# VectorE and ScalarE operations of an attention unit exchanged, and its output projections issued three units late

**Profile.** One profiled execution on the slowest core, in us unless ns is written; L12 is line 12 of the kernel. 1 busy time (PEld: TensorE's weight loads), 2 busy tenths in 40 slices (PEclk: granted clock), 3 DMA queues, 4 the chain that ended last, 5 costly groups with the idle time before them and its releaser, 6 DMA issues.

```text
span 171.5 us, 2654 instructions; the slowest of 8 cores (169.1 to 171.5 us)
## 1 busy us (share of the span) xinstructions
PE 155.1 (90%) x762; PEld 117.2 (68%) x762; DVE 128.0 (75%) x341; ACT 94.6 (55%) x309; POOL 84.0 (49%) x85
## 2 busy tenths in 40 slices
PE   7569799989859999999999999999999998599993
PEld 7444646768448867875885687679668775488872
DVE  2399076448999499979979997996999699873222
ACT  2015201175866677866867677578667767763110
POOL 1020211055348843884586389538648853891110
PEclk9969879999987999999999999999999999969999
DMA  4899970029951645174518426471500600000001
GB/s 98 221 322 321 325 275 13 6 47 261 371 239 63 204 166 199 46 249 137 231 31 338 155 94 174 195 245 31 216 2 4 204 40 0 0 4 0 0 0 61
DMA packets 5165, 23.95 MB, mean 140 GB/s; under 512 B 704, under 2 KB 1088, under 8 KB 3104
## 3 DMA queue, kind: packets, MB, share of 16 engines
q1 hardware_dynamic: 4752, 23.07, 39.6%
q10 hardware_dynamic: 400, 0.72, 1.8%
HBM read 23.53 MB, written 0.26 MB: 139 GB/s over the span
## 4 chain that ended last, share of the span: by engine, by line
PE 46%; DVE 28%; issue 10%; POOL 6%; DMA 4%; ACT 4%; DVEq 1%; POOLq 0%
PE bank L332 14%; DVE mix L858 6%; PE bank L318 4%; DMA x<-xs_dram 4%; PE bank L454 4%; PE bank L450 3%; PE bank L391 3%; DVE vmix L837 3%; POOL wo_lo L919 3%; PE bank L261 3%; DVE sc L817 2%; PE bank L441 2%; DVE linm L847 2%; PE bank L379 2%; DVE nmax_k L745 1%
## 5 line engine op out<-in xcount | busy, mean ns | idle before, releaser
L919 POOL TENSOR_TENSOR wo_lo<-wo_raw,wo_hi 128x512 fp32r<-128x512 f32 x32 | 41.0, 1294 | 4.2 <-ACT wo_hi L502 3.4
L318 PE MATMUL bank<-wq_raw,xT 128*128 128x512 f32 x64 | 30.2, 594 | 0.0
L332 PE MATMUL bank<-wkv_raw,xT 128*128 128x256 f32 x128 | 30.1, 379 | 0.0
L332 PEld LDWEIGHTS bank<-wkv_raw,xT 128*128 128x128 f32 x128 | 23.2, 190 | 3.0 <-issue 0.5
L897 POOL TENSOR_TENSOR rc_q<-rc_q,rs_q 128x512 f32<-128x512 f32 x8 | 11.4, 1423 | 25.8 <-DVE rs_q L737 25.8
L502 ACT ACTIVATE wo_hi<-wo_raw 128x512 fp32r<-128x512 f32 x32 | 19.8, 625 | 0.0
L858 DVE SCALAR_TENSOR_TENSOR mix<-sc,srec,linm 128x128 f32<-128x128 f32 x32 | 16.2, 564 | 1.7 <-DVE linm L847 1.6
L352 PE MATMUL bank<-wo_hi,o_r 128*128 128x512 f32 x32 | 16.8, 525 | 0.0
L318 PEld LDWEIGHTS bank<-wq_raw,xT 128*128 128x128 f32 x64 | 10.9, 190 | 7.9 <-issue 7.6
L605 ACT ACTIVATE sc<-sc,scmin 128x128 f32<-128x128 f32 x32 | 12.5, 391 | 5.2 <-DVE scmin L817 5.2
L817 DVE CUSTOM_DVE_ANT_0 sc<-bank,cst 128x128 f32<-128x128 f32 x32 | 7.5, 287 | 8.7 <-PE bank L391 8.7
(11 more groups left out here) (118 smaller groups left out, 341.6 us busy)
## 6 DMA issues: line engine op xcount, KB each, us to landing
wq_raw<-wq_dram SPq DMA_DIRECT2D x8, 1024.0 KB, 5.8
wo_raw<-wo_dram SPq DMA_DIRECT2D x8, 1024.0 KB, 6.2
wkv_raw<-wkv_dram SPq DMA_DIRECT2D x8, 512.0 KB, 6.5
effT<-fwT_dram SPq DMA_DIRECT2D x4, 256.0 KB, 9.1
cst<-consts_dram SPq DMA_DIRECT2D x1, 512.0 KB, 14.9
lora_sb<-lora_dram ACTq DMA_DIRECT2D x1, 384.0 KB, 6.4
x<-xs_dram SPq DMA_DIRECT2D x1, 256.0 KB, 6.2
x<-xs_dram ACTq DMA_DIRECT2D x1, 256.0 KB, 9.3
```

The lines of the kernel that those rows point to most:

```text
L318: mm = pe.matmul(q_bank[:, :], xT[:, k, OWN, :], wq_raw[u % QBUF][:, k, :], start=first, stop=last)
L332: mm = pe.matmul(kv_made_in[:, t, :, :], xT[:, k, t, :], wkv_raw[u % 2][:, k, :], start=k == 0, stop=k == KT - 1)
L919: pool.tensor_tensor(wo_lo[g % 2][:, h, :], wo_raw[g % 2][:, h, :], wo_hi[g % 2][:, h, :].bitcast(F32), ALU.subtract).then_inc(wo_lo_made, 1)
```

**Old kernel.**

| What | us |
| --- | --- |
| Time, median of 3 runs | 173.62 (172.94 to 173.73) |
| Profiled execution, its own time | 173.35 |
| Its span on the slowest core | 171.5 |
| Busy in the span: PE, DVE, ACT, POOL | 155.1, 128.0, 94.6, 84.0 |
| Busy in 80 to 95 us: PE, DVE, ACT, POOL | 14.59, 13.62, 10.71, 9.77 |
| Busy in 140 to 155 us (the last unit): PE, DVE, ACT, POOL | 12.09, 13.23, 10.05, 11.43 |

**Computes.**

```python
x = x + 0.5 * ffn(layernorm(x))          # ffn: (x W^T + x A^T B^T) / column_norm * magnitude
x = x + attn(layernorm(x))
x = x + 0.5 * ffn(layernorm(x))

def attn(hidden):                        # 32 query heads in 8 groups of 4, one k and v head a group, D = 128
    q, k, v = hidden @ Wq, hidden @ Wk, hidden @ Wv
    g = log_sigmoid(k) / 16
    o_lin = gla_scan(softmax(q), softmax(k), v, g)     # S = S * exp(g_t) + k_t v_t^T ; o_t = q_t S
    y = sliding_window_attn(rope(q), rope(k), v)       # window of 64
    o_ = (0.5 * y + 0.5 * o_lin).astype(bfloat16).astype(float32)
    return o_ @ Wo
```

**Change tried.** On ScalarE the copies of kraw, of kr to krT and of the turned mix to mT go; Abs, Relu and the exponentials of the decays, with the middle of G as bias, come. VectorE copies krT and mT, takes the sum of the gates in one scan out of PSUM, and no longer subtracts the middles; vmix is copied and k prepared from PSUM, and the linear weights are masked in place in PSUM, where mix reads them. Output projections of unit u are issued in unit u+3; o and the two halves of Wo have four buffers. In the last unit come those of three units.

```diff
-MOST = 85.0 * GATE_NORM
+MOST = math.exp(85.0)
...
+LAG = 3
+OBUF = LAG + 1
...
-                    pe.wait_ge(kv_copied, u)
+                    pe.wait_ge(k_rotated, u)
+                    pe.wait_ge(vmix_made, u)
...
                     pe.wait_ge(kr_copied, u)
+                    pe.wait_ge(summed, u)
...
+                if 0 < u and not last:
+                    project_kv(u + 1, (OWN,))
                 pe.wait_ge(k_roped, u + 1)
-                pe.wait_ge(kraw_copied, u + 1)
+                pe.wait_ge(summed, u + 1)
                 pe.transpose(kr_in[:, W:W + P], rc_k[u % 2][:, PAST, :], ident)
                 pe.transpose(kr_in[:, 0:P], rc_k[u % 2][:, OWN, :], ident).then_inc(kr_turned, 1)
-                if 0 < u and not last:
...
+                if last:
+                    output(u - 3, range(0, 2))
...
-                    if u >= 1:
-                        output(u - 1, range(0, 1))
+                    if u >= LAG:
+                        output(u - LAG, range(0, 1))
                 else:
-                    output(u - 1, range(0, GRP // 2))
-                    keep_warm(1, q_bank)
+                    output(u - 3, range(2, GRP))
+                    output(u - 2, range(0, 2))
...
-                    output(u - 1, range(GRP // 2, GRP))
+                    output(u - 2, range(2, 3))
...
-                    keep_warm(3, q_bank)
-                elif u >= 1:
-                    output(u - 1, range(1, GRP - 1))
+                    output(u - 2, range(3, GRP))
+                    output(u - 1, range(0, 2))
+                elif u >= LAG:
...
-                if 1 <= u and not last:
-                    output(u - 1, range(GRP - 1, GRP))
+                if LAG <= u and not last:
+                    output(u - LAG, range(GRP - 1, GRP))
...
-                pe.wait_ge(lin_masked, u + 1)
...
-            keep_warm(4, q_bank)
+            output(UNITS - 2, range(2, GRP))
...
-                if g >= 2:
-                    act.wait_ge(out_made, g - 1)
-                act.activation(wo_hi[g % 2][:, h, :], wo_raw[g % 2][:, h, :], ACT.Copy).then_inc(wo_hi_made, 1)
+                if g >= OBUF:
+                    act.wait_ge(out_made, g - OBUF + 1)
+                act.activation(wo_hi[g % OBUF][:, h, :], wo_raw[g % 2][:, h, :], ACT.Copy).then_inc(wo_hi_made, 1)
...
-            def copy_kraw(u):
+            def bend_gates(u):
                 act.wait_ge(kraw_turned, u + 1)
                 if u >= 1:
-                    act.wait_ge(logs_made, u)
-                act.activation(krawT[:, :], kraw_in, ACT.Copy).then_inc(kraw_copied, 1)
+                    act.wait_ge(summed, u)
+                act.activation(lnk[:, :], kraw_in, ACT.Abs).then_inc(abs_made, 1)
+                act.activation(kraw_in, kraw_in, ACT.Relu, scale=-1.0).then_inc(kraw_copied, 1)
             def soften(u):
                 act.wait_ge(abs_made, u + 1)
-                act.activation(lnk[:, :], lnk[:, :], ACT.Exp).then_inc(kexp_made, 1)
+                act.activation(lnk[:, :], lnk[:, :], ACT.Exp, scale=-1.0).then_inc(kexp_made, 1)
                 act.wait_ge(kexp_made, u + 1)
                 act.activation(lnk[:, :], lnk[:, :], ACT.Ln, bias=1.0).then_inc(kln_made, 1)
+            def open_gates(u):
+                d, m = dec[u % 2], mids[u % 2]
+                at_mids = G[:, P + W // 2 - 1:P + W + W // 2:W]
+                act.wait_ge(summed, u + 1)
+                if u >= 2:
+                    act.wait_ge(state_copied, u - 1)
+                    act.wait_ge(qg_made, u - 1)
+                    act.wait_ge(kg_made, u - 1)
+                act.activation(m[:, 0, :], at_mids, ACT.Copy, scale=-1.0 / GATE_NORM)
+                act.activation(m[:, 1, :], at_mids, ACT.Copy, scale=1.0 / GATE_NORM).then_inc(mids_made, 1)
+                act.wait_ge(mids_made, u + 1)
+                act.activation(d[:, 0:P + W], G[:, 0:P + W], ACT.Exp, scale=1.0 / GATE_NORM, bias=m[:, 0, 0:1])
+                act.activation(d[:, K_OWN], G[:, P:2 * P], ACT.Exp, scale=1.0 / GATE_NORM, bias=m[:, 0, 1:2])
+                for n in range(NB):
+                    block_n = slice(n * W, (n + 1) * W)
+                    a = act.activation(d[:, DQ][:, block_n], G[:, P:2 * P][:, block_n], ACT.Exp,
+                                       scale=-1.0 / GATE_NORM, bias=m[:, 1, n:n + 1])
+                a.then_inc(gates_made, 1)
...
-                act.wait_ge(kr_turned, u + 1)
+                open_gates(u)
                 if u >= 1:
                     act.wait_ge(scored, u)
-                act.activation(krT[:, :, :].rearrange("p n t -> p (n t)"), kr_in, ACT.Copy).then_inc(kr_copied, 1)
                 if u >= 1 and not last:
                     copy_o(u - 1)
...
-                act.wait_ge(dec_made, u + 1)
-                act.activation(dec[u % 2][:, 0:KEYS], dec[u % 2][:, 0:KEYS], ACT.Exp, scale=-1.0 / GATE_NORM)
-                act.activation(dec[u % 2][:, DQ], dec[u % 2][:, DQ], ACT.Exp, scale=1.0 / GATE_NORM)\
-                   .then_inc(gates_made, 1)
...
-                    copy_kraw(u + 1)
+                    bend_gates(u + 1)
...
-                act.wait_ge(m_turned, u + 1)
-                if u >= 1:
-                    act.wait_ge(pv_made, u)
-                act.activation(mT[:, :, :].rearrange("p r q -> p (r q)"), turn_bank[:, :], ACT.Copy).then_inc(m_copied, 1)
...
-                k = kv[i][:, :, 0, :]
+                k = kv_made_in[:, :, 0, :]
...
+                if u >= 2:
+                    dve.wait_ge(pv_made, u - 1)
+                dve.tensor_copy(vmix[i][0:W, :], kv_made_in[0:W, OWN, 1, :])
+                dve.tensor_copy(vmix[i][W:P, :], kv_made_in[W:P, PAST, 1, :]).then_inc(vmix_made, 1)
                 dve.tensor_tensor(rc_k[i][:, :, :], k, cos, ALU.mult)
...
-            def bend_gates(u):
+            def sum_gates(u):
                 dve.wait_ge(kraw_copied, u + 1)
-                dve.scalar_tensor_tensor(out=lnk[:, :], in0=krawT[:, :], scalar=-1.0, in1=krawT[:, :],
-                                         op0=ALU.mult, op1=ALU.min).then_inc(abs_made, 1)
-            def sum_gates(u):
                 dve.wait_ge(kln_made, u + 1)
-                dve.scalar_tensor_tensor(out=lnk[:, :], in0=krawT[:, :], scalar=0.0, in1=lnk[:, :],
-                                         op0=ALU.min, op1=ALU.subtract).then_inc(logs_made, 1)
-                dve.wait_ge(logs_made, u + 1)
-                if u == 0:
-                    dve.wait_ge(ones_made, 1)
-                dve.tensor_tensor_scan(G[:, :], ones[:, 0:1].to_broadcast([P, N]), lnk[:, :], 0.0, ALU.mult, ALU.add)\
-                   .then_inc(summed, 1)
-                dve.wait_ge(summed, u + 1)
-                if u >= 2:
-                    dve.wait_ge(state_copied, u - 1)
-                    dve.wait_ge(qg_made, u - 1)
-                    dve.wait_ge(kg_made, u - 1)
-                mids = [G[:, m:m + 1] for m in (P + W // 2 - 1, P + W + W // 2 - 1)]
-                d = dec[u % 2]
-                dve.tensor_scalar(d[:, 0:P + W], G[:, 0:P + W], mids[0], -MOST, ALU.subtract, ALU.max)
-                dve.tensor_scalar(d[:, K_OWN], G[:, P:2 * P], mids[1], -MOST, ALU.subtract, ALU.max)
-                for n in range(NB):
-                    block_n = slice(n * W, (n + 1) * W)
-                    m = dve.tensor_scalar(d[:, DQ][:, block_n], G[:, P:2 * P][:, block_n], mids[n], MOST,
-                                          ALU.subtract, ALU.min)
-                m.then_inc(dec_made, 1)
-            dve.memset(linm[:, 0:2, W:P], 0.0).then_inc(linm_cleared, 1)
+                if u >= 1:
+                    dve.wait_ge(gates_made, u)
+                dve.tensor_tensor_scan(G[:, :], kraw_in, lnk[:, :], 0.0, ALU.add, ALU.add).then_inc(summed, 1)
+            def copy_kr(u):
+                dve.wait_ge(kr_turned, u + 1)
+                if u >= 1:
+                    dve.wait_ge(scored, u)
+                dve.tensor_copy(krT[:, :, :].rearrange("p n t -> p (n t)"), kr_in).then_inc(kr_copied, 1)
+            def copy_m(u):
+                dve.wait_ge(m_turned, u + 1)
+                if u >= 1:
+                    dve.wait_ge(pv_made, u)
+                dve.tensor_copy(mT[:, :, :].rearrange("p r q -> p (r q)"), turn_bank[:, :]).then_inc(m_copied, 1)
             max_q(0)
             rotate_q(0)
             prepare_k(0)
             invert_q(0)
-            bend_gates(0)
             invert_k(0)
             sum_gates(0)
             for u in range(UNITS):
@@ -811,6 +822,7 @@
                     dve.tensor_tensor(effT[:, u - 1, :], effT[:, u - 1, :], colscale[:, :], ALU.mult)\
                        .then_inc(eff_scaled, 1)
+                copy_kr(u)
                 dve.wait_ge(scored, u + 1)
                 dve.nop(nofuse=True)
                 for r in range(ROWS):
@@ -822,47 +834,50 @@
                 dve.wait_ge(qs_turned, u + 1)
                 if u >= 1:
                     dve.wait_ge(pv_made, u)
```

(81 more changed lines are left out.)

**Outcome.** New time over old: 0.971, so faster.

The changed kernel takes 168.64 us (median) where the kernel before took 173.56 us in the same runs: a ratio of 0.971, with a 95% interval of 0.966 to 0.977. The profiled execution took 169.17 us itself, and its span on the slowest core is 167.1 us.

The account below looks back on a forecast made before the run. TensorE was taken to bound the middle, lacking only the mixed scores. Gains of 3.4 (wait), 2.5 (late projections) and 1 us (first and last unit) sum to 6.9 us, from 173.6 to 166.7 us, range 162.5 to 170.5.

Parts of the forecast that it names:

- The bound: Middle of the kernel, units 2 to 6: TensorE bounds it and lacks only the mixed scores; about 3.4 us of waiting goes.
- The path on VectorE: From scores to mixed scores: the chain of about 7.5 us falls to 6.0 us, under 6.9 us of TensorE work there.
- The late output projections: Units 1 and 2 lose 3.7 us of matmuls, the last unit takes two more projections; gain 2.5 us.
- The first and the last unit: Both ends of the kernel: the first and the last unit should give 1 us.
- The way to a slower end: TensorE waits twice a unit, for VectorE's mT copy and ScalarE's turned q copy: 177 us; chance of slower 0.09.

**Why the prediction was right in its time, and where a term of it failed.**

The main cause of the gain is one operand. VectorE's mix, which adds the window weights and the linear weights, read the linear weights from SBUF, beside the scores in SBUF, and now reads them from PSUM. With that alone the kernel went from 173.15 to 169.37 us; with it undone in the changed kernel (and vmix, the copy of v for this product, read from SBUF again) the time went to 174.52 us. Four mixes take 2.17 us from SBUF while GpSimd computes a wo_lo (the low part of Wo), 1.14 us from SBUF while GpSimd is idle, and 1.12 us with one tensor in PSUM while GpSimd computes. The Trainium skill has the rule, in "SBUF — State Buffer", section "SBUF: two separate sides": VectorE and GpSimd share one pair of ports, which an instruction holds to its end, and a VectorE instruction with two SBUF inputs meets it when GpSimd reads SBUF. The trace agrees: 2.17 against 1.12 us.

Point by point:

- The bound. The forecast held that TensorE bounds the middle and lacks only the mixed scores, 3.4 us over five units. The mechanism is right: the idle time of 0.28 to 0.36 us before the turned mix in units 2 to 5 is gone in the changed kernel, the five units 1 to 5 became 3.6 us shorter in sum (77.04 to 73.40 us on core 5), and the chain in a later unit is TensorE's work without a gap, 14.67 us. That 3.6 is so near to 3.4 is luck. Of the 3.4 us, 2.07 us is one wait in unit 0; the middle units have 1.4 us of it. They gained more than the idle time that is counted there: with the operand of mix alone each of units 2 to 4 became 0.6 us shorter, with all the operations exchanged 0.7 us. Why a stop of TensorE costs more than its counted idle time is not shown. Also, only units 2 to 4 lasted 15.4 us before; unit 5 lasted 15.04 and unit 6 13.28 us.
- The path on VectorE. It was estimated at 6.0 us from scores to mixed, under 6.9 us of TensorE work. In unit 2 it ran from the first masking at 74.72 us to the next instruction after mix at 80.46 us, 5.7 us. Right. But to be under 6.9 us is not enough by itself: with mix and vmix from SBUF in the changed kernel the path took 6.6 us, and the gain was gone all the same, as the copy of mT (the turned mix), which VectorE makes behind mix, the maximum and the rotation of q, came too late by 0.54 us in units 3 to 6. The forecast also spread the reason over vmix, mix and dec (the decays). In the middle units mix is enough: with the dec work put back on VectorE the kernel took 168.80 us, and with vmix left at 1022 ns and mix alone changed 169.37 us. Whether vmix alone would have been enough is not shown: its two copies became 0.7 us shorter on the same path, and no run changed them alone in the kernel before.
- The late output projections. This is the step that failed: "Units 1 and 2 can't shrink fully, as their VectorE and ScalarE chains then end last: 2.5 us." They gave nothing that can be told from the noise. The exchange of operations with the projections one unit late took 168.40 us, the late projections without the exchange 173.27 us (ratio 0.998, 0.995 to 1.001). With the operations exchanged, units 1 and 2 last 14.68 us with a projection and without one, since without it TensorE waits for VectorE: 0.33 us for mix and 0.75 us for the copy of mT in unit 2 (core 1). With that copy moved ahead of the rotation these units fell to 13.87 us, and the whole to 167.25 us; the same order with the projections one unit late was not run. The chain that ends last was named, but not measured against the work taken out: the path of VectorE around the unit was already as long as TensorE's.
- The first and the last unit. Forecast as 1 us; on core 5 the last scores to the end fell from 24.23 to 22.28 us, unit 0 from 15.88 to 14.63 us, unit 6 from 13.28 to 12.61 us, in sum 3.9 us. Against it stands a loss that was not foreseen. The first scores come 7.42 us after the first copy of k and v, where it was 5.09 us: the gates now stay in the PSUM bank that the turned k needs, so the transposes wait for the sum of the gates. (In the profiled run of the change it was 8.43 us on core 5, where TensorE had a granted clock of 0.65 from 38 to 42 us, that is, for a part of it 1.2 instead of 2.4 GHz, after 0.44 us of work in the 2 us before; the 7.42 us are from the run with the projections one unit late.) The two make 1.5 us.
- The sum. 3.6 from the middle, 0 from the late projections and 1.5 from the ends make 5.1 us; the median moved by 4.9. The forecast had 3.4 + 2.5 + 1 = 6.9.
- The way to a slower end. The wait for mT behind the rotation is there, but only in units 0 to 2, where no projection fills it; with mix and vmix from SBUF it is in units 0 to 6, and the kernel is no faster than before. The exponentials of the gates ahead of the copy of the turned q did not show as a wait of TensorE in the middle units.

The 2.0 us of the last stretch do not come from mix, or not in the same way. Its four mixes took 1.15 us there already before the change, as GpSimd's wo_lo ended when they began, and 1.12 us after it (core 5), and with the operand of mix alone changed the stretch is no shorter (24.78 us). What became shorter lies before them: from the first scores to the first mix it was 7.71 us and is 5.53 us. Before, the two vmix copies lay in it, 2.5 us beside GpSimd's wo_lo; in the changed kernel they are made one unit earlier, in 0.56 us. With mix and vmix from SBUF, vmix still one unit earlier, this part stays at 5.45 us, but a wo_lo now falls on the mixes, which take 2.32 us. That the moved vmix gives these 2 us is read from the timelines; no run moved it alone.

**What to carry to other kernels.**

Where VectorE reads two tensors from SBUF beside a busy GpSimd, compare the mean of the instruction with its time where GpSimd is idle, in the same trace. If it is on the path that TensorE waits for, leave one of the two tensors in PSUM, in place, before moving any other work. Before work is moved out of a unit to make it shorter, look for the path that goes around the unit on the other engines: if it is as long, the work comes back as a wait. And split a row of waits by unit before taking its sum as the price of the middle: here one wait in the first unit was more than half of it.

**What the runs showed of the hardware that was not expected.**

- A scan of 128x256 on VectorE took 1650 ns in the middle of the kernel before, with both tensors in SBUF, and 677 ns with one of them in PSUM. In the first unit of the kernel before, begun while GpSimd was idle, it took 0.69 us from SBUF too (core 5).
- Masking in place in PSUM, with PSUM both as input and output, cost as much as from PSUM to SBUF: 418 against 415 ns for 128x256.
- Some of GpSimd's operations became shorter too, though none of them changed: the scaling of es_k went from 992 to 614 ns on average, and that of es_q from 1398 to 1034 ns, between 80 and 110 us. Its wo_lo went the other way, from 1305 to 1379 ns.
